# Delta layer of a perceiver block: inverses in 64x64 quarters, out_w folded into the value weights, lr as a value column

## Chip, cores and metric

One NeuronCore of a Trainium2 chip runs the whole kernel. The metric is device time in microseconds, the median of several executions. Times below are on the axis of one profiled execution and count from the start of its span.

## The reference, cut to what matters

The layer is a cross-attention of 256 latents on 4096 context tokens, then the block below, then a mixture of eight experts. Only the delta layer is changed. N is 1, T = C = 256.

```python
def delta(x, gates_w, gates_b, lr_w, lr_b, out_w, out_b):
    qkv = x @ gates_w + gates_b
    q, k, v = jnp.split(qkv, 3, axis=-1)
    lr = x @ lr_w + lr_b
    k = k / jnp.linalg.norm(k, axis=-1, keepdims=True)
    K = jnp.tril(jnp.einsum('ntc,nsc->nts', k, k), k=-1)
    A = K + jnp.eye(T, dtype=x.dtype)
    u = jax.scipy.linalg.solve_triangular(A, v, lower=True)
    score = jnp.einsum('nsk,ntk->nst', q, k)
    y = jnp.einsum('nst,ntv->nsv', score, lr * u)
    return y @ out_w + out_b

x = x + delta(layernorm(x, dn_g, dn_b), gates_w, gates_b, lr_w, lr_b, out_w, out_b)
x = x + mlp(layernorm(x, mn_g, mn_b), w1, b1, w2, b2)
```

## The kernel before

The kernel is written out per engine: each engine has its own list of instructions in a fixed order (`block.sync`, `block.gpsimd`, `block.scalar`, `block.vector`, `block.tensor`), and semaphores with counted waits join them. Nothing reorders the work: an instruction that waits holds up all that stand behind it on its engine. Everything in the delta layer is float32 in tiles of 128 partitions; each float32 product appears in the profile as two passes with a weight load each.

The attention ends with `weighted_values`. TensorE (PE) then turns the attention output (`turn`, line 1561), multiplies it by the output weights (`by_token`, line 1564), and, while DVE and POOL compute the layer norm, fills the time with `keep_clock`, products of constants into a bank that nobody reads (lines 1560 and 1567). Then come keys (`kT`), queries (`qT`), the Gram matrix of the keys and the values.

The 256 tokens are two blocks of 128 (index b). For each, the inverse of its unit lower triangular matrix is built by doubling. `X` is the inverse so far, `XT` its transpose. Level 0 inverts blocks of two tokens directly (lines 1109 and 1113 on DVE). Each further level n joins neighbouring blocks of size s = 2, 4, ... 64: PE computes `bT[n]`, the Gram matrix masked to the corners of that level, times `X` (line 1604); DVE scales the result by the inverse squared lengths into `T1` (line 1128); PE computes `XT` times `T1` (line 1611) and `T1` times `XT` (line 1614); DVE subtracts them from `X` and `XT` (lines 1133 and 1137). The masks (`level`, `upper`) are loaded by SP into free room of `R`, and POOL multiplies them with the Gram matrix (line 549). There are six such levels (NLEV - 1), each with one product per block and step. Between the first and the second product of a level PE does other work (`between`): values, the learning rates `lr`, scores.

The solve follows: u of block 0 (line 1618), its effect on block 1 by the off-diagonal part of the Gram matrix (line 1620), a correction on DVE (line 1152), u of block 1 (line 1628), then y transposed from u and the scores, which ACT scaled by lr (lines 1625 and 1631), an evacuation by ACT and DVE, and the product with out_w (line 1635). DVE adds the result to the residual (line 1160) and the MLP's layer norm begins; `keep_clock(22)` fills PE's time (line 1636). The MLP and the experts follow.

POOL's only work in the chain of the layer norm is the power that gives 1/sqrt (line 463).

Of the kernel before, what the change touches and what calls it, by code (L numbers as in the profile page):

```python
# [12 lines left out]
ALU = mybir.AluOpType  # L13
# [62 lines left out]
NLEV = 7  # L76

# [8 lines left out]
def perceiver_layer(nc, x, ctx, ctxT, mask, wkvT, wqT, wlkvT, woT, gates, lrw, outw, w1, w2, gateT, wi, wo,  # L86
                    rows, cols, cols_ctx, consts, levels, key_ones, out):
    with ExitStack() as stack:
# [48 lines left out]
        eps_c = sb("eps_c", [P, 1])  # L137
        gt_sb = sb("gt_sb", [P, 2, E])
# [18 lines left out]
        def level_pair(h):  # L157
            return per_head_room[:, h, 2 * IT * C:2 * IT * C + 2 * P]

        def level(n):  # L160
            return level_pair(n // 2)[:, (n % 2) * P:(n % 2 + 1) * P]

        lower1 = level(0)

        def upper(n):
            return level(n + 1)
# [8 lines left out]
        S = sb("S", [P, 13248])  # L175
# [7 lines left out]
        wl = two(take(2 * 512))  # L183
        bw = take(512)
# [22 lines left out]
        wo_at = two(S[:, 3584:3584 + 2 * C])  # L207
# [19 lines left out]
        DELTA_W = pos[0]  # L227
        assert DELTA_W <= 8448
# [6 lines left out]
        vd = two(take(H2 * C))  # L235
        vs = two(take(H2 * C))
        score = two(take(H2 * T))
        yT = two(take(H2 * T))
# [4 lines left out]
        gram = v(take(3 * P), "p (b n) -> p b n", b=3)  # L243
        bT = v(take((NLEV - 1) * 2 * P), "p (l b n) -> p l b n", l=NLEV - 1, b=2)
        X = two(take(2 * P))
        XT = two(take(2 * P))
        T1 = two(take(2 * P))
        lv = two(take(2 * P))
# [103 lines left out]
        def _(sp):  # L352
# [73 lines left out]
            for h in range(HEADS):  # L426
                sp.wait_ge(sem("pv_done"), (h + 1) * NPAIR)
                sp.dma_start(level_pair(h), levels[:, 2 * h * P:2 * (h + 1) * P]).then_inc(sem("levels_in"), 16)
# [21 lines left out]
        def _(pool):  # L450
# [94 lines left out]
            pool.tensor_tensor(res2, xx, row2("out_b"), ALU.add).then_inc(sem("bias_added"), 1)  # L545
            pool.wait_ge(sem("gram_sb"), 1)
            pool.wait_ge(sem("levels_in"), 16 * HEADS)
            for n in range(NLEV - 1):
                pool.tensor_tensor(bT[:, n], gram[:, 0:3:2, :], upper(n + 1).unsqueeze(1).to_broadcast([P, 2, P]),
                                   ALU.mult).then_inc(sem("bT_ready"), 1)  # L550
                if n == 0:
                    power(R_KEY)
# [16 lines left out]
        def _(act):  # L569
# [9 lines left out]
            act.wait_ge(sem("ident_in"), 16)  # L579
            act.activation(id16[:], ident, ACT.Copy).then_inc(sem("id16_done"), 1)  # L580
# [129 lines left out]

            evac(oT[:, 0], bank[6][:, 0:T], "oT_mm", 1, "rowsT0_done")

# [6 lines left out]
            evac(gram[:, 2], bank[1][:, 0:P], "gram_mm", 2, "gram11_sb")  # L719
            act.wait_ge(sem("diag00"), 1)  # L720
# [1109 lines left out]
```

## Time and profile before

| | us |
|---|---|
| median of 3 runs (277.22 to 278.54) | 277.54 |
| the profiled execution | 278.15 |
| its span, first to last instruction | 276.0 |
| PE busy | 247.7 (90%) |
| DVE busy | 169.9 (62%) |
| ACT busy | 159.4 (58%) |
| POOL busy | 131.3 (48%) |

The profiled execution's own time has 2.15 us around the span. Busy shares are means over the stages: context and keys to about 90 us, attention to 163 us, delta layer from there to 200 us, MLP to 210 us, experts to the end. A PE that is busy by the record is not PE at its peak, since products are pipelined and their ends are modelled; the `keep_clock` products count as busy too. "Chain of waits" is the profile's list of the work that ended last, followed back from the last instruction.

### The profile page before, as it was taken

To read this page: it belongs to the slowest core of one execution; us is meant where nothing else is said; L and a number is where in the kernel's file an instruction comes from. 1 tells how busy PE (TensorE), PEld (TensorE's weight loads), DVE (VectorE), ACT (ScalarE), POOL (GpSimd) and SP (SyncE) were. 2 spreads that over 40 slices of the span, in tenths; PEclk is the share of its full clock that TensorE was granted. 3 is DMA by queue.
4 is the path that set the end of the run, shared out by engine and by line. 5 is a ranking of instruction groups with operands and counts; after the bars stand their busy time and mean duration, and the time that the engine had idled before them with its cause. 6 is when DMAs were issued, how large, how long until landed. Compare 5 with 4: busy or idle time off the path is not lost.

```text
span 276.0 us, 6393 instructions
## 1 busy us (share of the span) xinstructions
PE 247.7 (90%) x2329; PEld 188.3 (68%) x2329; DVE 169.9 (62%) x486; ACT 159.4 (58%) x312; POOL 131.3 (48%) x133
## 2 busy tenths in 40 slices
PE   7897789999997899999998978998789999999984
PEld 5675577777785688998887756787557734555552
DVE  3858588878878888898863246567357537222102
ACT  1156989999987799999999930211010323233211
POOL 2106899998974477878988833440022300000000
PEclk9999999999999999999999999999999999999999
DMA  6998967775221997450904629950000004087501
GB/s 119 219 215 170 251 168 187 199 193 126 39 42 25 289 392 318 141 188 7 316 7 132 194 66 373 411 236 4 0 0 2 0 2 152 7 299 269 189 0 38
DMA packets 35062, 41.28 MB, mean 150 GB/s; under 512 B 2904, under 2 KB 31320, under 8 KB 34904
## 3 DMA queue, kind: packets, MB, share of 16 engines
q1 hardware_dynamic: 34168, 40.26, 48.8%
q10 hardware_dynamic: 868, 0.66, 1.1%
q8 instruction: 17, 0.28, 0.4%
q14 instruction: 9, 0.07, 0.1%
HBM read 38.53 MB, written 0.26 MB: 141 GB/s over the span
## 4 chain that ended last, share of the span: by engine, by line
PE 46%; DVE 14%; ACT 12%; POOL 8%; issue 7%; DMA 1%; POOLq 0%; DVEq 0%; ACTq 0%
PE banks L1309 8%; PE banks L1741 7%; PE banks L1702 5%; ACT S L696 4%; POOL S L484 4%; PE banks L1515 4%; PE banks L1413 4%; PE banks L1489 3%; PE banks L1490 3%; POOL R L495 3%; PE banks L1323 3%; ACT banks L704 2%; PE banks L1518 2%; DVE S L939 1%; ACT S L624 1%
## 5 line engine op out<-in xcount | busy, mean ns | idle before, releaser
L532 POOL TENSOR_TENSOR S<-S 128x768 f16<-128x768 f32 (+1 forms) x34 | 54.8, 1614 | 15.0 <-ACT S L700 15.0
L939 DVE TENSOR_REDUCE S<-banks 128x2 f32<-128x512 f32 (+1 forms) x68 | 46.0, 683 | 3.1 <-PE banks L1413 1.6
L696 ACT ACTIVATE S<-banks 128x1024 f16<-128x1024 f32 x34 | 35.3, 1038 | 3.7 <-PE banks L1490 3.2
L1489 PE MATMUL banks<-S,R 66*128 66x256 f16 x136 | 32.0, 272 | 2.4 <-DVE S L1037 1.5
L1490 PE MATMUL banks<-S,R 128*128 128x256 f16 x136 | 32.1, 273 | 0.0
L1515 PE MATMUL banks<-R,S 128*128 128x129 f16 x272 | 28.2, 220 | 1.5 <-POOL S L532 1.0
L1309 PE MATMUL banks<-S 128*128 128x256 f32 (+3 forms) x112 | 25.6, 374 | 4.0 <-DVE S L1082 1.9
L700 ACT ACTIVATE S<-banks 128x768 f32<-128x768 f32 (+1 forms) x34 | 27.4, 807 | 0.0
L1518 PE MATMUL banks<-R,S 128*128 128x65 f16 x272 | 27.2, 192 | 0.0
L1413 PE MATMUL banks<-R,S 66*128 66x256 f16 (+1 forms) x134 | 25.3, 272 | 1.2 <-DMA R<-R 1.1
L1515 PEld LDWEIGHTS banks<-R,S 128*128 128x128 f16 x272 | 24.1, 97 | 3.1 <-POOL S L532 1.5
L1037 DVE TENSOR_TENSOR S<-banks,S 128x256 f16<-128x256 f32 (+1 forms) x34 | 14.9, 440 | 17.1 <-ACT banks L704 12.6
L1309 PEld LDWEIGHTS banks<-S 128*128 128x128 f32 (+1 forms) x112 | 18.4, 176 | 9.2 <-ACT S L584 3.5
L484 POOL TENSOR_TENSOR S<-S 128x256 f16<-128x256 f32 x32 | 20.8, 671 | 7.7 <-ACT S L617 7.5
L1518 PEld LDWEIGHTS banks<-R,S 128*128 128x128 f16 x272 | 24.0, 97 | 0.3
L1316 PE MATMUL banks<-S 64*128 64x256 f32 x192 | 23.2, 386 | 1.1 <-DMA S<-in_ctxT_dram 1.1
L463 POOL TENSOR_TENSOR rstd<-var_eps,mhalf 128x2 f32<-128x2 f32 x7 | 5.5, 795 | 39.2 <-DVE var_eps L813 33.1
L584 ACT ACTIVATE S<-banks 128x256 f32<-128x256 f32 (+2 forms) x7 | 2.8, 399 | 35.3 <-PE banks L1297 23.5
L1316 PEld LDWEIGHTS banks<-S 64*128 64x128 f32 x192 | 17.9, 187 | 4.7 <-DVE S L862 1.5
L495 POOL TENSOR_TENSOR R<-S,R 128x512 f16<-128x512 f32 (+1 forms) x17 | 19.2, 1127 | 3.8 <-DVE R L994 2.7
L489 POOL TENSOR_TENSOR S<-S,small 128x512 f32<-128x512 f32 x16 | 16.7, 1044 | 6.6 <-DVE small L934 6.6
L1323 PE MATMUL banks<-ones,id 128*128 128x256 f16 x154 | 18.6, 273 | 0.0
(222 smaller groups left out, 504.3 us busy)
## 6 DMA issues: line engine op xcount, KB each, us to landing
R<-in_wo_dram SPq DMA_DIRECT2D x11, 1024.0 KB, 5.9
R<-in_wi_dram SPq DMA_DIRECT2D x6, 1024.0 KB, 12.1
wi_res<-in_wi_dram SPq DMA_DIRECT2D x5, 1024.0 KB, 11.6
S<-in_ctxT_dram SPq DMA_DIRECT2D x16, 192.0 KB, 4.3
R<-R SPq DMA_DIRECT2D x16, 128.0 KB, 2.5
S<-in_ctx_dram SPq DMA_DIRECT2D x8, 192.0 KB, 5.5
R<-in_ctxT_dram SPq DMA_DIRECT2D x8, 192.0 KB, 3.6
wi_res<-in_ctxT_dram SPq DMA_DIRECT2D x8, 192.0 KB, 4.6
```

Source lines behind the costliest of these rows:

```text
L484: ins = pool.tensor_tensor(k16[:, s, t, :, DH:2 * DH], a, k16[:, s, t, :, 0:DH], ALU.subtract)
L495: pool.tensor_tensor(room[:, :, :, VL:VL + DH], v(v32[:, s], "p t (h d) -> p t h d", h=HEADS), room[:, :, :, 0:DH], ALU.subtract).then_inc ...
L532: pool.tensor_tensor(p_lo[:, k % PV_RING, 0:n], prob[:, k % PROB_RING, 0:n], p_hi[:, k % PV_RING, 0:n], ALU.subtract).then_inc(sem("plo0_d ...
L696: act.activation(p_hi[:, k % PV_RING], both, ACT.Exp, scale=1.0 / (RANGE * RANGE)).then_inc(sem("exp_high"), 1)
L939: dve.tensor_reduce(pmax[:, :, bass.ds(i, 1)], v(bank[banks + s], "p (a k) -> p a k", a=2), AX.X, ALU.max).then_inc(sem("max_done"), 1)
L1309: ins = pe.matmul(dst, lhsT[k], rhs[k], start=k == 0, stop=k == n - 1)
L1316: ins = pe.matmul(dst[l], stationary[half, k], moving[half, k], start=k == 0, stop=k == NCK - 1)
L1413: ins = pe.matmul(bank[banks + s][:, a * T:(a + 1) * T], qT_max[0:KR, h, a * P:(a + 1) * P], keyA[0:KR, h, bass.ds(i * PAIR, PAIR)], start ...
L1489: pe.matmul(into[:, t * T:(t + 1) * T], keyA[0:KR, h, at], qT_exp[0:KR, h], start=True, stop=False)
L1490: ins = pe.matmul(into[:, t * T:(t + 1) * T], keyB[:, h, at], qT_hh[:, h], start=False, stop=True)
L1515: pe.matmul(bank[4 + h % 2][:, a * VD:a * VD + VL + DH], p_hi[:, s, at], values[:, 0:VL + DH], start=i == 0 and t == 0 and a == 0, stop=la ...
L1518: ins = pe.matmul(bank[4 + h % 2][:, a * VD:a * VD + VL], p_lo[:, s, at], values[:, 0:VL], start=False, stop=last, skip_group_check=True)
```

## The change

Four things are changed, all in the delta layer and just ahead of it.

- out_w is folded into the value part of the gate weights: PE transposes that part and its bias (`gvT`, at the end of the attention), multiplies by out_w, and ACT stores the product as `gvf` with bias `bvf`. The solve then gives u already multiplied by out_w, the product of scores and u is the output (`token_mm`) with tokens on the partitions, and y transposed, its evacuations and the product with out_w are gone.
- lr becomes column 257 of the values: `gvf` and `bvf` have C + 1 columns, and the separate products and the addition for lr are gone.
- The inverses are built in four diagonal blocks of 64 (Q) in place of two of 128. Two of them lie in partitions 0 to 63 and two in 64 to 127, so `X`, `XT` and `T1` are [128, 2, 64]. A level's step on PE is four products of 64x64 (`by_quarters`), each with weights, moving operand and result in one half of the partitions; a step on DVE is one instruction for all. Five levels are done so; a last step joins two quarters to each block through `corner`, into `XTf`, full size. The Gram matrix is computed in the parts that are needed, into one bank.
- The effect of block 0 on block 1 is precomputed: `WT`, the off-diagonal part (`cross`) times the second inverse, which is evacuated by ACT, so u of block 1 is one accumulation of two products. The scores of block 1 come before those of block 0, split over the levels (`score_part`).

`keep_clock` counts change: 12 to 6 and 22 to 7 ahead of the layer, 2 in each level, 22 to 31 behind it. Tiles in `S` move by a few columns. Below are the added lines; the removed ones are in the functions above.

```diff
@@ -425,7 +436,11 @@
+                if h < 2:
+                    mine = (slice(2, 6), slice(0, 7, 6))[h]
+                    for i in quarter:
+                        sp.dma_start(spare_room(h, (4, 2)[h])[i], v(levels, "p (l c) -> p l c", c=P)[i, mine, i]
+                                     ).then_inc(sem("levels_in"), 16)
...
@@ -543,10 +558,12 @@
+            pool.wait_ge(sem("levels_in"), 64)
+            pool.wait_ge(sem("id16_done"), 1)
+            pool.tensor_tensor(signed, ident_q[:], lower1, ALU.subtract).then_inc(sem("signed_ready"), 1)
...
+            for n in range(NLEV - 2):
+                pool.tensor_tensor(bT[:, n], gram, upper(n).unsqueeze(1).to_broadcast([P, 2, Q]),
                                    ALU.mult).then_inc(sem("bT_ready"), 1)
...
@@ -577,6 +594,8 @@
+            for i in quarter:
+                act.activation(ident_q[i], ident[i, i], ACT.Copy)
...
@@ -708,7 +727,18 @@
+            act.wait_ge(sem("fold_mm"), 1)
+            for m in range(2):
+                ins = act.activation(gvT[m], bank[m][:, 0:C + P], ACT.Copy)
+            ins.then_inc(sem("fold_done"), 1)
...
+            act.wait_ge(sem("tables_in"), 80)
+            act.activation(bvf[:, C:C + 1], row("lr_b"), ACT.Copy)
+            act.activation(gvf[:, :, C], lrw_sb[:], ACT.Copy)
+            act.wait_ge(sem("fold_mm"), 2)
+            for m in range(2):
+                act.activation(gvf[:, m, 0:C], bank[6 + m][:, 0:C], ACT.Copy)
+            act.activation(bvf[:, 0:C], bank[6][:, C:2 * C], ACT.Copy).then_inc(sem("fold_done"), 1)
...
@@ -716,24 +746,26 @@
+            act.wait_ge(sem("diag_taken"), 1)
+            act.activation(gram, two(bank[1][:, 0:T])[:, :, 0:Q], ACT.Copy).then_inc(sem("gram_sb"), 1)
+            act.activation(corner[0:Q], two(bank[1][0:Q, 0:T])[:, :, Q:P], ACT.Copy).then_inc(sem("gram_sb"), 1)
...
                                ).then_inc(sem("qT_done"), 1)
+            act.wait_ge(sem("neg_done"), 1)
+            act.wait_ge(sem("gram_mm"), 2)
+            act.activation(cross, bank[5][:, 0:P], ACT.Copy, scale=neg_len2[:, 1:2]).then_inc(sem("gram_sb"), 1)
...
+                act.activation(vs[:, a], vd[:, a, 0:C], ACT.Copy, scale=rstd[:, 2 * R_KEY + a:2 * R_KEY + a + 1]
                                ).then_inc(sem("vs_ready"), 1)
...
+            for a in (1, 0):
+                act.wait_ge(sem("score_mm"), 2 - a)
+                act.activation(score[:, a], bank[3 - a][:, 0:T], ACT.Copy, scale=vd[:, a, C:C + 1]
                                ).then_inc(sem("score_done"), 1)
...
+            evac(WT, bank[5][:, 0:P], "u_mm", 2, "wt_done")
...
@@ -1095,64 +1127,53 @@
+            dve.memset(XTf[Q:P, :, 0:Q], 0.0)
+            own = two(bank[1][:, 0:T])[:, :, 0:Q]
...
+            dve.wait_ge(sem("id16_done"), 1)
+            link(dve.tensor_tensor(lv, own, ident_q[:].unsqueeze(1).to_broadcast([P, 2, Q]), ALU.mult), "diag_taken")
...
+            dve.wait_ge(sem("signed_ready"), 1)
+            dve.wait_ge(sem("gram_sb"), 2)
             for b in range(2):
...
+                ins = dve.scalar_tensor_tensor(X[:, b], own[:, b], inv_len2[:, b:b + 1], signed, ALU.mult, ALU.mult)
+            ins.then_inc(sem("x_next"), 1)
...
+            dve.wait_ge(sem("xtt_mm"), 1)
+            dve.tensor_copy(v(XT, "p b n -> p (b n)"), bank[6][:, 0:P]).then_inc(sem("xt_next"), 1)
...
+                dve.wait_ge(sem("fold_done"), 2)
+                dve.tensor_tensor(vd[:, a], bank[2 + a][:, 0:C + 1], bvf, ALU.add
                                   ).then_inc(sem("vd_ready"), 1)
...
+            t1_at, xx_at, xt_at = (two(bank[n][:, 0:P]) for n in (0, 4, 6))
+            scale = inv_len2.unsqueeze(2).to_broadcast([P, 2, Q])
+            for n in range(NLEV - 2):
+                dve.wait_ge(sem("t1_mm"), n + 1)
+                dve.tensor_tensor(T1, t1_at, scale, ALU.mult).then_inc(sem("t1_done"), 1)
+                dve.wait_ge(sem("xx_mm"), n + 1)
+                dve.tensor_tensor(X, X, xx_at, ALU.subtract).then_inc(sem("x_next"), 1)
+                dve.wait_ge(sem("xtt_mm"), n + 2)
+                if n < NLEV - 3:
+                    dve.tensor_tensor(XT, XT, xt_at, ALU.subtract).then_inc(sem("xt_next"), 1)
+                else:
+                    for i in quarter:
+                        ins = dve.tensor_tensor(XTf[i, :, i], XT[i], xt_at[i], ALU.subtract)
+                    ins.then_inc(sem("xt_next"), 1)
...
+                if n == 2:
...
+            dve.wait_ge(sem("t1_mm"), NLEV - 1)
+            dve.tensor_tensor(T1[Q:P], t1_at[Q:P], scale[Q:P], ALU.mult).then_inc(sem("t1_done"), 1)
+            dve.wait_ge(sem("xtt_mm"), NLEV)
+            dve.tensor_scalar(XTf[0:Q, :, Q:P], xt_at[0:Q], -1.0, None, ALU.mult).then_inc(sem("xt_next"), 1)
...
+            evac(u[:, 1], bank[6][:, 0:C], "u_mm", 3, "u_done")
...
@@ -1557,83 +1578,120 @@
+            pe.wait_ge(sem("delta_weights_in"), 80)
+            pe.wait_ge(sem("tables_in"), 80)
+            pe.wait_ge(sem("exp_done"), DUOS - 1)
+            pe.wait_ge(sem("plo1_done"), DUOS - 1)
+            for m in range(2):
+                mine = slice(m * P, (m + 1) * P)
+                for k in range(2):
+                    pe.transpose(bank[m][:, k * P:(k + 1) * P], gw[:, k, 2 * C + m * P:2 * C + (m + 1) * P], ident)
+                ins = pe.transpose(bank[m][:, C:C + P], row("gates_bv")[:, mine], ident)
+            ins.then_inc(sem("fold_mm"), 1)
+            keep_clock(6, bank[2])
...
+            pe.wait_ge(sem("fold_done"), 1)
...
+            for k in range(2):
+                product(bank[6 + k][:, 0:C], [gvT[m][:, k * P:(k + 1) * P] for m in range(2)],
+                        [ow[:, m] for m in range(2)])
+            product(bank[6][:, C:2 * C], [gvT[m][:, C:C + P] for m in range(2)], [ow[:, m] for m in range(2)]
+                    ).then_inc(sem("fold_mm"), 1)
+            keep_clock(7, bank[4])
...
+            pe.wait_ge(sem("fold_done"), 2)
...
+            for b in range(2):
+                for k in range(2):
+                    for i, n in ((0, P), (1, Q)):
+                        at = b * P + i * Q
+                        ins = pe.matmul(bank[1][quarter[i], b * P:b * P + n], kT[:, k, at:at + Q], kT[:, k, at:at + n],
+                                        start=k == 0, stop=k == 1, skip_group_check=True)
+            ins.then_inc(sem("gram_mm"), 1)
...
+            by_token((bank[2], bank[3]), nT, gvf, "v_mm", (0,))
+            pe.wait_ge(sem("qT_done"), 1)
+            pe.wait_ge(sem("x_next"), 1)
             for b in range(2):
...
+                for i in quarter:
+                    ins = pe.matmul(bank[6][i, b * Q:(b + 1) * Q], X[i, b], ident_q[i], start=True, stop=True)
+            ins.then_inc(sem("xtt_mm"), 1)
+            def by_quarters(dst, stationary, moving):
+                for b in range(2):
+                    for i in quarter:
+                        ins = pe.matmul(dst[i, b * Q:(b + 1) * Q], stationary[i, b], moving[i, b], start=True, stop=True)
+                return ins
+            def values_part(k):
+                return pe.matmul(bank[3][:, 0:C + 1], nT[:, k, P:T], gvf[:, k], start=k == 0, stop=k == 1)
+            def score_part(a, k):
+                if k == 0:
+                    pe.wait_ge(sem("vd_ready"), 2 - a)
+                    pe.wait_ge(sem("qT_done"), 2)
+                return pe.matmul(bank[3 - a][:, 0:T], kT[:, k, a * P:(a + 1) * P], qT[:, k], start=k == 0, stop=k == 1)
...
                 if n == 0:
...
+                    product(bank[5][:, 0:P], [kT[:, k, P:T] for k in range(2)], [kT[:, k, 0:P] for k in range(2)]
+                            ).then_inc(sem("gram_mm"), 1)
                 if n == 1:
...
+                    values_part(0)
+                if n == 2:
+                    values_part(1).then_inc(sem("v_mm"), 1)
+                if n == 3:
+                    score_part(1, 0)
+                if n == 4:
+                    score_part(1, 1).then_inc(sem("score_mm"), 1)
+            for n in range(NLEV - 2):
...
+                pe.wait_ge(sem("x_next"), n + 1)
+                by_quarters(bank[0], bT[:, n], X).then_inc(sem("t1_mm"), 1)
...
+                pe.wait_ge(sem("t1_done"), n + 1)
+                pe.wait_ge(sem("xt_next"), n + 1)
+                by_quarters(bank[4], XT, T1).then_inc(sem("xx_mm"), 1)
+                by_quarters(bank[6], T1, XT).then_inc(sem("xtt_mm"), 1)
+                keep_clock(2, bank[1])
+            pe.wait_ge(sem("x_next"), NLEV - 1)
+            low, high = quarter
+            for b in range(2):
+                ins = pe.matmul(bank[0][high, b * Q:(b + 1) * Q], corner[low, b], X[low, b], start=True, stop=True)
+            ins.then_inc(sem("t1_mm"), 1)
+            score_part(0, 0)
+            pe.wait_ge(sem("t1_done"), NLEV - 1)
+            pe.wait_ge(sem("xt_next"), NLEV - 1)
+            for b in range(2):
+                ins = pe.matmul(bank[6][low, b * Q:(b + 1) * Q], T1[high, b], XTf[high, b, high], start=True, stop=True)
+            ins.then_inc(sem("xtt_mm"), 1)
+            score_part(0, 1).then_inc(sem("score_mm"), 1)
+            pe.wait_ge(sem("xt_next"), NLEV)
+            pe.wait_ge(sem("vs_ready"), 1)
+            pe.matmul(bank[4][:, 0:C], XTf[:, 0], vs[:, 0], start=True, stop=True).then_inc(sem("u_mm"), 1)
+            pe.wait_ge(sem("gram_sb"), 3)
+            pe.matmul(bank[5][:, 0:P], cross, XTf[:, 1], start=True, stop=True).then_inc(sem("u_mm"), 1)
...
+            pe.matmul(bank[6][:, 0:C], XTf[:, 1], vs[:, 1], start=True, stop=False)
+            pe.wait_ge(sem("wt_done"), 1)
...
+            pe.matmul(bank[6][:, 0:C], WT, u[:, 0], start=False, stop=True).then_inc(sem("u_mm"), 1)
...
             for a in range(2):
...
+                pe.matmul(bank[a][:, 0:C], score[:, 0, a * P:(a + 1) * P], u[:, 0], start=True, stop=False)
...
             for a in range(2):
...
+                pe.matmul(bank[a][:, 0:C], score[:, 1, a * P:(a + 1) * P], u[:, 1], start=False, stop=True
+                          ).then_inc(sem("token_mm"), 1)
+            keep_clock(31, bank[4])
```

## Rows read from the trace of the kernel before

**Rows 1.** The page: busy us, share of the span, instructions; clock in 40 slices.
```profile
PE 247.7 (90%) x2329; PEld 188.3 (68%) x2329; DVE 169.9 (62%) x486; ACT 159.4 (58%) x312; POOL 131.3 (48%) x133
...
PEclk9999999999999999999999999999999999999999
```

**Rows 2.** Windows: us; PE, PEld, DVE, ACT, POOL busy (count); PEclk, DMA share, GB/s.
```profile
178.00:193.10 15.10, 13.20 (x89) 11.43 (x89) 10.84 (x41) 1.96 (x4) 4.35 (x6) 1.00 0.37 148
193.10:199.82 6.72, 5.08 (x20) 3.40 (x21) 1.90 (x5) 0.38 (x1) 0.00 (x0) 1.00 0.00 0
```

**Rows 3.** Chain of waits from 170 us on: start, us, what.
```profile
176.00 0.30 DVE S L1102
...
176.32 0.43 DVE var_eps L1103
...
177.64 1.04 DVE S L1113 x2
...
178.72 0.49 PE banks L1604 x2
...
193.07 0.71 PE banks L1618 x2
...
199.82 0.44 DVE S L1160
...
203.58 0.85 PE banks L1297 x4
...
236.55 3.60 PE banks L1741 x32
```

**Rows 4.** Timeline (start, us, engine, line) and groups (busy, mean ns), delta layer.
```profile
164.95 1.97 PE L1309 MATMUL banks<-S 128*128 128x256 f32 x8 [0.63 <-ACT S L584]
...
179.98 0.75 PE L1611 MATMUL banks<-S 128*128 128x128 f32 x4
...
182.86 0.69 PE L1611 MATMUL banks<-S 128*128 128x128 f32 x4
...
190.94 0.61 PE L1604 MATMUL banks<-S 128*128 128x128 f32 x4
...
L1309 PE MATMUL banks<-S 128*128 128x256 f32 x44 | 10.9, 388 | 1.5 <-DVE S L1082 1.2 <-DVE S L1122 0.2
L1604 PE MATMUL banks<-S 128*128 128x128 f32 x24 | 4.1, 287 | 0.3 <-DVE S L1113 0.2
```

**Rows 5.** Timeline where 64-row or 64-column weights meet 128-wide ones.
```profile
61.30 0.60 PE L1316 MATMUL banks<-S,wi_res 64*128 64x256 f32 x4
...
61.83 0.62 PE L1405 MATMUL banks<-id,S 128*128 128x128 f16 x8
...
242.56 1.03 PE L1702 MATMUL banks<-R,S 128*64 128x512 f32 x4
...
243.52 0.61 PE L1753 MATMUL banks<-S 128*128 128x256 f16 x4
```

**Rows 6.** Timeline from the end of the attention to the first masked Gram matrix.
```profile
162.30 1.47 PE L1323 MATMUL banks<-ones,id 128*128 128x256 f16 x12
...
163.61 0.70 PE L1297 MATMUL banks<-cst,S 128*128 128x128 f32 x4
...
164.35 0.38 ACT L584 ACTIVATE S<-banks 128x256 f32<-128x256 f32 x1 [3.63 <-PE banks L1297]
...
166.75 2.56 PE L1323 MATMUL banks<-ones,id 128*128 128x256 f16 x22
...
170.00 0.84 PE L1297 MATMUL banks<-cst,S 128*128 128x128 f32 x4 [0.69 <-DVE S L822]
...
170.88 0.38 ACT L584 ACTIVATE S<-banks 128x256 f32<-128x256 f32 x1 [6.14 <-PE banks L1297]
...
176.32 0.73 POOL L549 TENSOR_TENSOR S<-S,R 128x256 f32<-128x256 f32 x1 [4.15 <-ACT S L721]
```

More of the change, by code:

```diff
@@ L76 @@
 NLEV = 7
+Q = P // 2
 C_ID = 0
@@ L137, in perceiver_layer @@
         eps_c = sb("eps_c", [P, 1])
+        ident_q = sb("ident_q", [P, Q])
+        quarter = (slice(0, Q), slice(Q, P))
         gt_sb = sb("gt_sb", [P, 2, E])
@@ L183, in perceiver_layer @@
         wl = two(take(2 * 512))
+        BW_AT = pos[0]
         bw = take(512)
@@ L226, in perceiver_layer @@
         w2_sb = two(take(2 * C))
-        DELTA_W = pos[0]
-        assert DELTA_W <= 8448
+        gvf = two(take(2 * (C + 1)))
+        assert pos[0] <= WO_AT
+        pos[0] = WO_AT + 2 * C
+        bvf = take(C + 1)
+        gvT = [take(C + P), region(S, KEY_STAGE + PROB_RING * POOL_LO + PV_RING * WIDE)[0](C + P)]
+        assert pos[0] <= BW_AT + C
         x1 = two(take(H2 * C))
@@ L234, in perceiver_layer @@
         qT = two(take(H2 * T))
-        vd = two(take(H2 * C))
+        vd = two(take(H2 * (C + 1)))
         vs = two(take(H2 * C))
         score = two(take(H2 * T))
-        yT = two(take(H2 * T))
+        WT = take(P)
         u = two(take(H2 * C))
@@ L242, in perceiver_layer @@
         hm = two(take(H2 * T))
[L243 to L248, printed above, removed]
+        cross = take(P)
+        gram = two(take(2 * Q))
+        corner = two(take(2 * Q))
+        bT = v(take((NLEV - 2) * 2 * Q), "p (l b n) -> p l b n", l=NLEV - 2, b=2)
+        X = two(take(2 * Q))
+        XT = two(take(2 * Q))
+        XTf = two(take(2 * P))
+        T1 = two(take(2 * Q))
+        lv = two(take(2 * Q))
+        signed = take(Q)
         x2 = xbuf
@@ L1586, in between @@
             def between(n):
                 if n == 0:
-                    by_token((bank[2], bank[3]), nT, gw[:, :, 2 * C:3 * C], "v_mm", (1,))
+                    product(bank[5][:, 0:P], [kT[:, k, P:T] for k in range(2)], [kT[:, k, 0:P] for k in range(2)]
+                            ).then_inc(sem("gram_mm"), 1)
                 if n == 1:
-                    pe.wait_ge(sem("tables_in"), 80)
-                    pe.wait_ge(sem("vd_ready"), 1)
-                    for a in range(2):
-                        ins = product(bank[2][:, C + a:C + a + 1], [nT[:, k, a * P:(a + 1) * P] for k in range(2)],
-                                      [lrw_sb[:, k:k + 1] for k in range(2)])
@@ L1595, in between @@
-                    ins.then_inc(sem("lr_mm"), 1)
-                if n in (2, 3):
-                    pe.wait_ge(sem("vd_ready"), 2) if n == 2 else pe.wait_ge(sem("lr_ready"), 1)
-                    by_channel((bank[3], bank[2]), qT, kT, "score_mm", (n - 2,))
-            for n in range(NLEV - 1):
+                    values_part(0)
[5 more added lines that the diff above has]
+                    score_part(1, 1).then_inc(sem("score_mm"), 1)
@@ L1613, in _ @@
-                for b in range(2):
-                    pe.matmul(bank[6 + b][:, 0:P], T1[:, b], XT[:, b], start=True, stop=True
-                              ).then_inc(sem("xtt_mm"), 1)
-            pe.wait_ge(sem("xt_next"), 2 * NLEV - 1)
+                pe.wait_ge(sem("t1_done"), n + 1)
[3 more added lines that the diff above has]
+                keep_clock(2, bank[1])
```

105 lines of the change are left out of this document (8 added, 97 removed).

## The prediction

> **What bounds the kernel now.** I read the page first. TensorE (PE) is busy for 247.7 of 276.0 us and its granted clock stays at 1.00, the 2.4 GHz level, in all 40 slices [rows 1, 2]. That average hides stages with different limits, so I read next the busy time by stretch: in the delta layer DVE is busy for 10.8 us of 15.1 beside PE's 13.2, and in the stretch after it PE waits again [rows 2]. Third, the chain of waits, which decides: from 176 to 200 us it alternates between PE and DVE [rows 3]. This is a recursion in which each step needs the one before, with little to overlap it, so nearly every hop lies on the path. ACT, POOL and DMA appear in it only in single links. So what the change is worth is read from hops on this chain, and everything behind 199.82 us should move as a whole: the MLP and the experts depend on the delta layer's output, and no load is on the way any more, DMA's share being 0.00 from 193.1 us to 199.82 [rows 2].
>
> The delta layer's chain has three parts, which I price one by one: up to the first level product (its second block starts at 178.72), the levels (to 193.07) and the solve with the output (to 199.82, where the first addition on DVE starts) [rows 3].
>
> **Prices.** A float32 product is two passes. Eight 256-column passes take 1.97 us with 0.39 for one, so they follow at (1.97-0.39)/7 = 0.226; four 128-column passes take 0.61 with 0.29 for one, at (0.61-0.29)/3 = 0.107 [rows 4]. Pace goes with the columns, so I estimate 0.057 for 64 columns (half of 0.113, half again of 0.226). A DVE operation of 128 x 128 with one side in PSUM takes 0.30 [rows 3]; handing over, as the gaps between links of the chain show, some 0.02 to 0.04.
> Products whose weights fill only part of the array run side by side: the expert products with 64-column weights take 3.60 us for 32 passes of 256 columns, 0.1125 each, half of 0.226 [rows 3]. Going from one tile form to another costs the overlap: the transposes after the 64-row products begin at 61.83 while those end at 61.90, and the 128-wide products after 64-column ones at 243.52 against 243.59, so a new form starts some 0.07 ahead of the end of the old one [rows 5]. Products of one form overlap by latency less pace, 0.29-0.107 = 0.18.
>
> **One quarter burst, q.** by_quarters issues four 64x64 products, 8 passes. Bounds: 4 x 0.057 = 0.23 if the two diagonal tiles run side by side, 8 x 0.057 = 0.46 if they go one after another, 8 x 0.107 = 0.86 if a narrow pass is not shorter than a 128-column one. The trace has no pass of 64 float32 columns and no product of a quarter tile. The nearest rows (64-row and 64-column tiles, both paired) speak for the low end, but short passes leave fixed costs bare: I take the middle of the first two, 0.35. Its result comes q+0.18 after its start.
> Row tiles: the rows show 64-row pairs that write two different banks, and 64-column pairs (full rows) that share one [rows 5]; by_quarters pairs two row tiles in one bank, which no row shows. The Trainium skill, TensorEngine Tiling (Array Packing), section Restrictions and Gotchas, says that different row tiles cannot access the same PSUM bank at once. By that rule q would be 0.46; it is a rival below.
>
> **Part 1, ahead of the levels.** Fold: PE loses keep_clock(12) and gets 6 transposes (0.13 each by four in 0.70) and keep_clock(6) (0.11 each: 22 in 2.56 against 12 in 1.47): 0.78+0.66 = 1.44 against 12 x 0.11 = 1.31, so the attention output is turned some 0.15 later [rows 6]. ACT's two evacuations for it (384 columns, some 0.5 each, by 0.38 for 256) lie between 163.3 and 164.3, before its next one at 164.35. Then 12 fold passes (2.7 us) and keep_clock(7) (0.77) replace keep_clock(22) (2.56): they begin at about 166.7 and end at 170.2, and the turn that they precede began at 170.00 and is itself 0.15 later [rows 6]; three more ACT evacuations of 0.38 end at 170.75 against 170.88. All are hidden with 0.1 us to spare; without that cover up to 1.0. Behind the new wait for the fold in PE's queue stand the query product and the Gram product. I charge 0.15, range 0 to 1.0. SP issues four level loads as before, of smaller pieces, long ahead, and POOL's `signed` and ACT's small copies lie in idle time: nothing, and nothing in front of them on the chain.
> Gram: 16 narrow passes, paired, some 0.9 us, against 8 wide and 4 half-wide, 1.3 (if not paired, 1.35). Diagonals: before, DVE waited for ACT between the two multiplications (176.00), and needed T1 twice and then X twice, 178.68 being the end of X [rows 3]. Now one multiplication (0.30), a reduction (0.3; 0.43 now for twice the elements [rows 3]), a reciprocal (0.2) and two half-size X (0.25 each): X is ready at about 176.6. But PE is later: Gram from 174.17, a change of form, then 8 passes of 0.226 for queries and values: 177.05. The transposes of X take one q. First level product at 177.40 instead of 178.72: **1.3 us gained**. POOL's first bT (0.73 now, half as large then [rows 6]) is there before it, at 176.4.
>
> **Part 2, the levels.** PE does q, a filler, then two bursts, then keep_clock(2). The filler starts 0.07 before the first burst ends, and two 256-column passes take 0.70 [rows 3]; the next burst starts 0.07 before that ends, at q+0.18-0.07+0.70-0.07 = q+0.74. DVE's T1 (ready at q+0.6) is hidden behind it. Two bursts (2q+0.18) and keep_clock (0.38 for two, with 0.07 off at either side) make **a level 3q+1.16**, 2.21 at q = 0.35; DVE's X, ready 0.15 earlier, is hidden too. Five levels: 11.05. The corner step has two products at half a burst each, a filler between and two short DVE operations: some 1.77. Sum 12.8, against 193.07-178.72 = 14.35 for six levels now, the first two of which stand 2.9 apart [rows 3, 4]. **1.5 us gained.** XT and the values lie on DVE behind X; if the 0.3 us cover of keep_clock were gone, they would cost nothing yet, as the next burst that needs XT comes 1.1 us into the level.
>
> **Part 3, solve and output.** Before: u0, DVE, Gram times u0, DVE, u1, DVE, y, DVE, out_w, 6.75 us [rows 3]. Now u0 (0.71), DVE (0.42, about the addition of 0.44 at 199.82), WT times u0 (0.71), DVE (0.42), and the last product (0.71) [rows 3]: with hand-overs 3.1, and PE is 0.2 late because four passes of the first half of the output (0.9) stand before the second: 3.3. The WT evacuation on ACT (0.3, ready near 1.15 after the start) runs beside u0's on DVE. **3.45 us gained.** keep_clock(31) (3.4 to 3.5) ends about 0.2 before the turn, which comes 3.76 behind the first addition [rows 3]; hidden, at worst 0.3.
>
> **Sum.** 1.3+1.5+3.45 = 6.3 us. The profiled execution took 278.15 (276.0 span, 2.15 around it): 271.85. The median of the runs is 0.6 lower at 277.54, so 271.2.
> What q is worth: five levels of 3q, the transposes and the corner, 17q. The gain is gone at q = 0.35+6.3/17 = 0.72, or 0.09 per pass.
>
> **Rivals.**
> (a) The two tiles run fully side by side, q = 0.23: 17 x 0.12 = 2.0 less, 269.2. For it: the paired rows; against it: the short passes.
> (b) The tiles of a pair follow each other, by the bank rule cited above or for another reason, q = 0.46: 1.9 more, 273.1. For it: a pairing that no row shows.
> (c) Slower: a narrow pass is not shorter than a 128-column one, so q = 0.86, a level takes 3.74, and the burst becomes the bound: 17 x 0.51 = 8.7 more, 279.9. Against it: every pace in the trace goes with the columns. It decides from 0.09 us per pass on.
> (d) The clock falls to its 1.2 GHz level in the levels. Each pass doubles: 5 x (1.05+0.43+0.22) = 8.5 more, 279.7. For it: nothing in this trace, which never shows that level. Against it: PE would keep passes in flight for nearly all of a level, and the clock stood at 1.00 through a stretch where PE was busy for 76% [rows 2].
> (e) The change brings nothing: the fold costs its full 1 us (0.85 more), start and levels are no shorter than before (2.8 more) and a late WT takes 2 of the gain behind them: 276.9.
>
> **How the numbers follow.** Forecast 271.2: 0.50 (its own range 270 to 272.5); (a) 0.15; (b) 0.22; (c) 0.05; (d) 0.03; (e) 0.05. The range takes in (a), (b) with up to 1 us of lost cover in front, and leaves (c) to (e) out: 268.5 to 274.5. About 0.5%, 1.4 us, is what a measurement of this kernel can tell from no change. Faster 0.87, same 0.06, slower 0.07.
>
> **What would show it.** The distance of level bursts in the timeline (2.2 forecast, 1.85 for a, 2.5 for b, 3.7 for c); the starts of a pair's passes, 0.06 apart or nearly together; the first addition of the output at about 193.5; the turn after the fold at 170.1; and the granted clock at 1.00. A clock below that, a PE that waits for the fold, or levels longer than 3.2 us would make the prediction wrong.

## The result and the profile after

| | before | after |
|---|---|---|
| median | 278.04 (277.22 to 278.62) | 270.37 (268.85 to 270.54) |
| profiled execution | 278.15 | 270.36 |
| its span | 276.0 | 268.6 |

Four executions each on one chip; the ratio is 0.970, with a 95% interval of 0.965 to 0.975: 7.7 us faster. The page of after, busy us, share and instructions, and the granted clock in 40 slices [rows 1]:

```profile
PE 245.4 (91%) x2409; PEld 185.3 (69%) x2409; DVE 163.0 (61%) x464; ACT 162.0 (60%) x322; POOL 129.2 (48%) x133
...
PEclk9999999999999999999999999999999999999998
```

PE's busy time falls by only 2.3 us, while the span falls by 7.4: what went away is waiting. The stretches that answer to [rows 2], first level product to solve and solve to first addition:

```profile
176.40:187.94 11.54, 11.54 (x162) 7.75 (x158) 5.83 (x21) 1.85 (x4) 2.40 (x5) 1.00 0.50 195
187.94:191.34 3.40, 3.40 (x18) 2.75 (x17) 0.85 (x3) 0.75 (x2) 0.00 (x0) 1.00 0.00 0
```

PE now shows as busy for all of both, at a granted clock of 1.00, and DVE for half of the first (5.83 of 11.54, where it had 10.84 of 15.10 [rows 2]). The chain of waits (start, us, what), which alternated between PE and DVE before [rows 3]:

```profile
159.72 0.97 DVE S L1069
...
176.23 0.38 PE banks L1623 x8
...
178.42 0.38 PE banks L1630 x8
178.80 0.63 PE banks L1634 x2
179.43 0.61 PE banks L1630 x16
180.04 0.33 PE banks L1344 x2
180.36 0.38 PE banks L1630 x8
...
188.20 0.45 PE banks L1679 x2
188.64 0.22 PE banks L1681 x2
188.87 0.43 PE banks L1683 x2
189.30 0.63 PE banks L1686 x2
189.93 0.86 PE banks L1689 x4
190.80 0.86 PE banks L1692 x4
...
241.33 8.06 DMA R<-in_wi_dram
...
249.43 1.94 PE banks L1749 x8
```

From 176 to 191 us there is no DVE hop left on it: a level is 0.38 for the burst of T1 (L1630 x8), 0.63 for the filler (L1634), 0.61 for the double burst (x16) and 0.33 for keep_clock (L1344), 1.94 in all, and each begins where the one ahead ends.

**Where the time went.** In the trace of before, the attention's last subtraction on DVE (line 1037) starts at 160.75; in that of after (line 1069) at 159.72. From these marks:

| | before | after | gained |
|---|---|---|---|
| start to the subtraction | 160.75 | 159.72 | 1.03 |
| to the first level product | 17.97 | 16.72 | 1.25 |
| the levels | 14.35 | 11.50 | 2.85 |
| solve to first addition | 6.75 | 3.40 | 3.35 |
| first addition to the end | 76.18 | 77.26 | -1.08 |
| span | 276.0 | 268.6 | 7.40 |

The first level product is at 178.72 before [rows 3] and at 176.44 after (before, it is that of the second block, which the chain waits for; the first block's is at 178.08), the solve starts at 193.07 and 187.94 (there with the weight load of its first product), the first addition at 199.82 and 191.34. The three middle rows, 7.45 us, are the delta layer. The first and the last row are not, and nearly cancel; the experiments show what they are. The loss at the end is in the chain above: the load of the third late expert weight, issued at 241.33, lands 8.06 us later, and its product (L1749) waits for it.

### The profile page after: what moved, and what is told of

Same layout as the page of the kernel before. It is cut to its first block, busy times and chain, and to the rows that moved or that the text cites. A ratio compares the mean times of both kernels' runs of the same rounds, so it can differ in the third digit from the quotient of the medians.

```text
span 268.6 us, 6536 instructions
## 1 busy us (share of the span) xinstructions
PE 245.4 (91%) x2409; PEld 185.3 (69%) x2409; DVE 163.0 (61%) x464; ACT 162.0 (60%) x322; POOL 129.2 (48%) x133
## 4 chain that ended last, share of the span: by engine, by line
PE 47%; ACT 13%; DVE 10%; POOL 8%; issue 7%; DMA 4%; POOLq 0%; SPq 0%; DVEq 0%; ACTq 0%
PE banks L1330 6%; PE banks L1799 5%; PE banks L1344 4%; ACT S L715 4%; PE banks L1760 4%; POOL S L499 4%; PE banks L1536 4%; PE banks L1434 4%; PE banks L1510 3%; PE banks L1511 3%; DMA R<-in_wi_dram 3%; POOL R L510 3%; ACT banks L723 2%; PE banks L1539 2%; PE banks L1630 2%
## 5 line engine op out<-in xcount | busy, mean ns | idle before, releaser
L715 ACT ACTIVATE S<-banks 128x1024 f16<-128x1024 f32 x34 | 35.3, 1037 | 3.7 <-PE banks L1511 3.2
L1330 PE MATMUL banks<-S 128*128 128x256 f32 (+4 forms) x100 | 22.6, 372 | 3.1 <-DVE S L1114 1.9
L1330 PEld LDWEIGHTS banks<-S 128*128 128x128 f32 (+1 forms) x100 | 16.5, 175 | 7.7 <-ACT S L603 2.5
L1344 PE MATMUL banks<-ones,id 128*128 128x256 f16 x152 | 19.2, 273 | 0.0
L1799 PE MATMUL banks<-R,S 128*64 128x256 f32 x160 | 18.4, 382 | 0.0
```

The source lines that it names most:

```text
L715: act.activation(p_hi[:, k % PV_RING], both, ACT.Exp, scale=1.0 / (RANGE * RANGE)).then_inc(sem("exp_high"), 1)
L1330: ins = pe.matmul(dst, lhsT[k], rhs[k], start=k == 0, stop=k == n - 1)
L1799: ins = pe.matmul(bank[p % 2][at:at + W, 0:C], hT[:, p % 2, i, at:at + W], wo_of(e)[:, i], start=i == 0, stop=i == IT - 1)
```

## The experiments

Each was run beside the kernel before. Of every profiled execution four marks are read: the attention's last subtraction, the first addition, the distance from one level to the next, and the end.

| run | median, us | ratio (95%) | subtraction at | to first addition | level | addition to end |
|---|---|---|---|---|---|---|
| before | 278.04 | | 160.75 | 39.07 | | 76.18 |
| after | 270.37 | 0.970 (0.965 to 0.975) | 159.72 | 31.62 | 1.94 | 77.26 |
| after again | 270.85 | 0.974 (0.971 to 0.977) | 160.80 | 31.63 | 1.94 | 76.57 |
| no keep_clock in levels | 270.64 | 0.972 (0.969 to 0.976) | 160.34 | 31.50 | 1.94 | 77.46 |
| filler last | 270.56 | 0.974 (0.971 to 0.977) | 159.99 | 32.32 | 2.09 | 76.19 |
| tile after tile | 270.95 | 0.974 (0.971 to 0.977) | 160.22 | 31.93 | 2.00 | 77.25 |
| input weights first | 270.16 | 0.971 (0.966 to 0.976) | 159.75 | 31.61 | 1.94 | 76.14 |
| fillers split | 270.57 | 0.971 (0.967 to 0.975) | 159.91 | 31.24 | 1.87 | 77.65 |
| both of these | 269.58 | 0.969 (0.965 to 0.972) | 159.19 | 31.24 | 1.87 | 76.17 |
| no fold | 272.51 | 0.981 (0.978 to 0.985) | 159.91 | 33.81 | 1.94 | 76.18 |
| no WT | 271.98 | 0.979 (0.975 to 0.983) | 160.36 | 33.26 | 1.94 | 76.18 |
| before, thinner fillers | 276.06 | 0.993 (0.990 to 0.996) | 159.86 | 37.39 | about 2.1 | 76.15 |

The code ahead of the subtraction does the same work in all of them, but for small copies and the loads of the masks, yet the subtraction starts anywhere from 159.19 to 160.80. Medians that differ by less than a microsecond are therefore told apart here by the stretches, not by the totals.

**The changed kernel once more.** No edit.

> The changed kernel once more, unchanged. Two pieces of the first comparison lie outside the delta layer: the attention ended 1.0 us earlier, and the wait for the third late expert weight cost 1.0 us. Theory: both come from transfers whose times vary from execution to execution, so in this execution either may be gone, while the delta layer repeats to 0.1 us (level distance 1.94, 26.9 us from the last value product of the attention to the first addition of the output on DVE). Rival: both belong to the change (moved tiles, other loads) and repeat: the attention's last subtraction at 159.7, the wait at the third late weight 0.8 us again.

The middle repeats within 0.01 us (31.63 against 31.62; the 26.9 us named above was a misreading of where that stretch begins). The two pieces outside it moved: the subtraction starts 1.08 later than in the first profile, and there is no wait for the third late weight. The chain there:

```profile
241.23 0.15 issue
241.38 3.65 PE banks L1760 x16
...
246.47 3.60 PE banks L1799 x32
250.08 1.72 PE banks L1749 x8
```

So the 1.03 gained ahead and at least most of the 1.08 lost behind belong to the execution and not to the change. The end's 76.57 is some 0.4 over the other runs without that wait. It lies at the second late weight, whose load took 7.3 us where it took 6.8 in the first profile: its product (L1760) starts 0.15 late and takes 3.65 where it took 3.43 in runs in which nothing was waited for.

**Is keep_clock in the levels needed, and what does it cost?**

```diff
                 by_quarters(bank[6], T1, XT).then_inc(sem("xtt_mm"), 1)
-                keep_clock(2, bank[1])
```

> keep_clock(2) is taken out of the five levels. Theory (a level is bound by its filler and by hand-overs, the two extra products fill DVE's subtraction): the next burst starts when X is ready, 0.1 us earlier per level, 0.5 us in all, level distance 1.84, granted clock 1.00. Rival (the clock falls without them): passes in levels take about double, level distance 2.5 to 3.5, several us slower. Second rival (change of tile form costs more than thought): 0.2 us or more gained per level.

The level stays at 1.94, and the clock at its upper level through the levels. The gain that was hoped for did not come, and the timeline shows why: PE, with nothing to do, now waits for DVE's X (line 1158).

```profile
178.97 0.45 PE L1630 MATMUL banks<-S 64*64 64x64 f32 x8 [0.25 <-DVE S L1158]
179.34 0.70 PE L1634 MATMUL banks<-S 128*128 128x257 f32 x2
179.97 0.68 PE L1630 MATMUL banks<-S 64*64 64x64 f32 x16
180.91 0.45 PE L1630 MATMUL banks<-S 64*64 64x64 f32 x8 [0.25 <-DVE S L1158]
```

keep_clock fills the time in which X comes back; in the levels it costs no more than the 0.12 us by which the middle is shorter without it (31.50 against 31.62), and no run here shows that it is needed.

**Where the filler stands.** It goes behind the double burst, in place of keep_clock.

```diff
                 by_quarters(bank[0], bT[:, n], X).then_inc(sem("t1_mm"), 1)
-                between(n)
...
-                keep_clock(2, bank[1])
+                between(n)
```

> The level's other work (Gram part, values, scores) moves from behind the first burst to the end of the level, in the place of keep_clock(2); the addition of the second values moves one level later. Theory (a change of tile form waits for the products before it): the second burst starts when T1 is ready, 0.15 us earlier, but the next level's first burst waits for a whole filler, 0.63 in place of 0.31: level distance about 2.1 in place of 1.94, 0.8 us slower in all. Rival (no cost at a change of form): distance about 1.75, 1 us faster.

The level took 2.09, 0.15 more and as expected, and from subtraction to first addition it was 0.70 more, five levels of it. The chain has its DVE hop back (T1, line 1156) where the filler covered it before:

```profile
178.83 0.40 PE banks L1630 x8
179.23 0.02 issue
179.25 0.30 DVE S L1156
179.55 0.04 issue
179.60 0.68 PE banks L1630 x16
180.28 0.63 PE banks L1634 x2
180.91 0.40 PE banks L1630 x8
```

The median doesn't show it: it is 0.19 above after's, and the profiled execution had no wait for the third weight.

**Do the two tiles run side by side?** First by the order in which a burst issues its four products: both of the lower tile, then both of the upper.

```diff
-                for b in range(2):
-                    for i in quarter:
+                for i in quarter:
+                    for b in range(2):
```

> In every burst the two products of the low tile come before the two of the high tile, where low and high alternated. Same work. Theory (neighbouring products on the two diagonal tiles run side by side, 8 passes in 0.23 us): a burst now takes nearly the time of unpaired passes, 0.35 to 0.46, so three bursts per level and five levels cost 17 times 0.12 to 0.23, 2.0 to 3.9 us more, level distance 2.3 to 2.6. Rival (a narrow pass just takes 0.029 us, paired or not): nothing changes, distance 1.94.

The level took 2.00, not the 2.3 or more that was expected of an order in which no neighbours can be paired: a burst took 0.46 (0.45 before), a double burst 0.73 (0.68). Eight passes one after the other at the 0.057 measured next would need 7 x 0.057 + 0.22 = 0.62. The tiles overlap even with four passes of one tile ahead of the other's in program order. The starts of single passes in the trace agree: 178.94, 178.96, 179.05, 179.06, 179.11, 179.12, 179.17 and 179.18 here, and 178.35, 178.35, 178.45, 178.46, 178.51, 178.52, 178.57 and 178.58 in after, in pairs 0.01 apart either way; the trace doesn't say which tile each of them is on. So order proves nothing about pairing, and the pace was measured by itself, in one execution: 64 passes each with the two tiles in one bank (L1630), in a bank each (L1700), and all on one tile (L1708), put behind the last product of the delta layer. Their results are read by nobody.

```diff
+            for n in range(8):
+                by_quarters(bank[4], bT[:, n % 5], X)
...
+            for n in range(8):
+                one_bank_each(bT[:, n % 5], X)
...
+            for n in range(8):
+                one_tile(bT[:, n % 5], X)
...
```

> Ahead of keep_clock(31), in PE's idle stretch behind the delta layer, stand products into banks that nobody reads, as a direct measure: 8 bursts by quarters into one bank (64 passes), 8 bursts with the low tile into one bank and the high tile into another (64 passes), 8 bursts with all four products on the low tile (64 passes), then four times a burst and one 128-wide keep_clock product. Theory (diagonal tiles run side by side; 0.057 per pass of one tile): 0.029 per pass in the first and second stretch, 1.9 us each, and 0.057 in the third, 3.7 us; each change of form starts 0.07 before the end of what precedes it. Rival (row tiles cannot share a PSUM bank at once): first stretch 3.7 us, second 1.9. Second rival (passes of 64 columns take 0.029 on any tile): 1.9 us in all three.

The weight loads in the timeline, one for each pass:

```profile
191.89 1.94 PEld L1630 LDWEIGHTS banks<-S 64*64 64x64 f32 x64 [0.33 <-issue]
...
193.75 1.95 PEld L1700 LDWEIGHTS banks<-S 64*64 64x64 f32 x64
...
195.62 3.81 PEld L1708 LDWEIGHTS banks<-S 64*64 64x64 f32 x64
...
199.29 0.37 PEld L1630 LDWEIGHTS banks<-S 64*64 64x64 f32 x8
```

From start to start: (193.75-191.89)/64 = 0.029 per pass in one bank, (195.62-193.75)/64 = 0.029 in two, (199.29-195.62)/64 = 0.057 on one tile. The granted clock is 1.00 in all three. The tiles run fully side by side, and sharing a bank costs them nothing. A burst of eight passes is q = 8 x 0.029 = 0.23. In the last stretch, bursts and keep_clock products in turn, each form begins 0.06 to 0.07 before the end of the one ahead, as expected.

**The wait at the end.** SP issues the three late input weights ahead of the late output weights, where each output weight, waiting for PE, stood ahead of the next input weight.

```diff
                              ).then_inc(wi_sem(X_WI[k]), 16)
+            for k in range(NX):
+                ex = sp.value_load(exid[0:1, k:k + 1], min_val=0, max_val=E - 1)
                 sp.wait_ge(sem("pair_mm"), X_WO[k] // 2 + 1)
```

> SP issues the three late expert input weights one after another as their slots come free, and the output weights after them; before, each input weight stood behind the wait for an output weight's slot. Theory (the 1.0 us lost behind the delta layer is a transfer whose 8 us no longer fit into the 7.3 us between its issue and its use, in some executions): the third late product starts without a wait for its weights, the stretch from the first addition of the delta output to the end is 76.2 us in every execution, 0 to 1 us faster than the changed kernel. Rival (the wait only moves to an output weight): still 77.2.

The third weight's load is issued at 223.3 instead of 241.3, the wait is gone, and first addition to end takes 76.14. The median of 270.16 can't be told from after's. The loss of 1.1 to 1.5 us stood in four of the profiled executions with the old order (after, no keep_clock, tile after tile, fillers split: 77.25 to 77.65). PE stands idle there for 0.26 to 1.29 us ahead of the third late product, and in tile after tile for 0.39 ahead of the second too. In the rest the third weight is waited for by no more than the 0.2 of the kernel before. What decides it is the load's own time: it is issued 50.0 us behind the first addition in before as in after, its product could start some 7.3 us later, and it took 8.06 to 8.52 us where it was waited for and 6.6 to 7.0 in the other runs of the table with the old order. With the new order it took 8.8, with 25 us between issue and use. Why the load's time differs is left open.

**A shorter level, and both together.** The fillers are cut in halves, the second of which takes keep_clock's place; the second addition to the values on DVE moves a level later. Then the same with the input weights first.

```diff
-                between(n)
+                between(n, 0)
...
-                keep_clock(2, bank[1])
+                between(n, 1)
```

> The level's other work is cut into halves of 128 columns; one half stands between the bursts as before, the other in the place of keep_clock(2). Theory (a level is T1's way plus X's way; the 256-column filler overhangs T1's way by 0.2 us, and X's way hides 0.3): the second burst starts 0.77 after the first in place of 1.00, level distance 1.70 in place of 1.94, 1.0 to 1.2 us faster than the changed kernel. Rival (each added change of form costs as much as the halves save): 1.94, no change.

> Both of the former two edits together. Theory: the gains add, 1.0 to 2.0 us below the changed kernel, 268.7 to 269.7 us, ratio to the kernel before some 0.967. Rival (the experts take the shorter levels back in waits for weights): no better than the better one alone.

The level fell to 1.87, not to 1.70: a half filler takes 0.42 in the chain, not half of 0.63.

```profile
178.52 0.38 PE banks L1630 x8
178.90 0.42 PE banks L1635 x2
179.32 0.66 PE banks L1630 x16
179.97 0.42 PE banks L1635 x2
```

Two 128-column passes in the timeline last 0.49, and the next form begins 0.07 before their end, so each stay between two bursts costs some 0.2 beyond its passes (2 x 0.107 = 0.21). The Trainium skill, TensorEngine Tiling (Array Packing), section Key Properties, says that a change of tiling mode drains TensorE. These 0.2 agree with it. The middle gains 0.38 us, in both runs alike. With the end's wait gone too the median was 269.58 and the ratio 0.969, the lowest here, though its interval overlaps with after's. Beside this run the kernel before took 278.72, beside after 278.04, so the ratios say more than the 0.8 between the medians.

**The fold alone undone.** Values without out_w, y transposed, its evacuations and the product with out_w are back, and the fold's work ahead of the layer is out.

```diff
-                pe.matmul(bank[a][:, 0:C], score[:, 0, a * P:(a + 1) * P], u[:, 0], start=True, stop=False)
+                pe.matmul(bank[6 + a][:, 0:T], u[:, 0, a * P:(a + 1) * P], score[:, 0], start=True, stop=False)
...
+            moved("rowsT*_done", 2)
+            by_token((bank[0], bank[1]), nrm, ow, "token_mm")
```

> The changed kernel with only the fold of out_w undone: values go in unmultiplied, y is computed transposed, evacuated by ACT and DVE and multiplied by out_w as before the change; keep_clock counts 12, 22 and 22 as before. Theory (the fold takes one evacuation and one product off the path and hides its own work in PE's idle time): from u of block 1 to the first addition 2.85 us in place of 0.95, 1.9 us slower than the changed kernel in that part; the stretch from the attention's last subtraction to the first level burst stays at 16.7. Rival (the fold's products cost in front what they save behind): that stretch is 0.5 to 1 us shorter without them.

From the first solve product to the first addition it took 193.72-188.44 = 5.28, against 191.34-188.20 = 3.14 with the fold (both starts as on the chain, where the product ahead ends): 2.14 back. From u of block 1 to the first addition it took 193.72-190.63 = 3.09 in place of 0.95, the same 2.14, where 1.9 was expected.

```profile
188.44 0.45 PE banks L1662 x2
...
189.54 0.63 PE banks L1669 x2
190.18 0.86 PE banks L1672 x4
191.04 0.88 PE banks L1675 x4
...
191.94 0.44 DVE S L1110
...
192.52 1.12 PE banks L1327 x4
...
193.72 0.44 DVE S L1178
```

The last evacuation (L1110) and the product with out_w (L1327) follow the u products one after another. In front nothing came back: from the subtraction to the first level burst it took 176.68-159.91 = 16.77, against 16.72 with the fold. The fold's own work is hidden.

**WT alone undone.** The effect of block 0 on block 1 goes by a product with u, a correction on DVE and a second solve product again.

```diff
-            pe.matmul(bank[6][:, 0:C], XTf[:, 1], vs[:, 1], start=True, stop=False)
-            pe.matmul(bank[6][:, 0:C], WT, u[:, 0], start=False, stop=True).then_inc(sem("u_mm"), 1)
+            pe.matmul(bank[5][:, 0:C], cross, u[:, 0], start=True, stop=True).then_inc(sem("u_mm"), 1)
...
+            pe.matmul(bank[6][:, 0:C], XTf[:, 1], vs[:, 1], start=True, stop=True).then_inc(sem("u_mm"), 1)
```

> The changed kernel with only the precomputed WT undone: u of block 0 is multiplied by the off-diagonal Gram part, DVE corrects the values of block 1, then u of block 1 is computed, as before the change. Theory (WT takes one product and one DVE step off the path): from u of block 0 on DVE to the end of u of block 1 on DVE 2.6 us in place of 1.3, 1.3 us slower in that part. Rival (ACT's evacuation of WT costs what it saves): under 0.5 us slower.

From the end of one u evacuation to that of the other it took 192.42-189.77 = 2.65, against 190.39-189.10 = 1.29: 1.36 us back, as expected, and 1.64 up to the first addition.

**Quarters, or only thinner fillers?** The levels of before had whole products of values, lr and scores between their two steps in the first four levels. Here the kernel before keeps its 128-wide inverses, and each of its six levels gets one such product; lr is its bias alone (the lr products are left out).

```diff
-                if n == 0:
-                    by_token((bank[2], bank[3]), nT, gw[:, :, 2 * C:3 * C], "v_mm", (1,))
...
+                if n < 2:
+                    ins = pe.matmul(bank[3][:, 0:C], nT[:, n, P:T], gw[:, n, 2 * C:3 * C], start=n == 0, stop=n == 1)
```

> The kernel before the change, 128x128 inverses as they were, but with the other work of the levels spread thinly, one product (two passes) per level as in the changed kernel. The products for lr are left out: lr is its bias alone, so the output lacks that part. Theory (the levels became shorter because their other work became thinner and DVE's steps fewer; quarters as such save little, as a level with no other work stood 1.76 apart before): level distance about 1.95, the stretch from the first level product to the first product of the solve 11.7 to 12.2 us in place of 14.35, 2 us or more faster than the kernel before. Rival (the quarters make the levels shorter): 13.4 us or more, under 1 us faster.

From the first level product (177.83) to the solve (190.49) it took 12.66, against 14.35 in before: 1.69 less. That lies between what the theory allowed (12.2) and what its rival did (13.4), so both have a share.

```profile
179.08 0.50 PE banks L1610 x2
...
179.61 0.54 DVE S L1133 x2
180.15 0.45 DVE S L1137 x2
180.60 0.34 DVE S L1122
180.94 0.27 DVE S L1128
...
181.25 0.50 PE banks L1610 x2
```

Of the 2.85 us that the levels gained, about 1.7 is less work between their steps, with lr out of the way, and about 1.15, the remainder if the two add up, the quarters themselves with their merged DVE steps. Quarters beside the old, thicker products were not run, nor was lr as a column alone, so this split is argued from a difference. The rows show what 128-wide blocks leave bare: 0.54 (X), 0.45 (XT), 0.34 and 0.27 (T1) on DVE in a row, as X, XT and T1 take two instructions each; the 0.34 (L1122) is the addition to the values, which the changed kernel has too, but not on the chain.

## Why the forecast held, and where it was off

- **Part 1, 1.3 us forecast, 1.25 measured.** The turn ahead of the levels begins at 169.07, 9.35 behind the subtraction where it was 9.25 [rows 6]: 0.1 late, charged at 0.15. Undoing the fold gained nothing in front. That the sum fits within 0.05 is in part luck: the transposes of X begin 0.14 later than said (16.44 behind the subtraction, not 16.30) and take 0.28 to the first level product, not 0.35.
- **Part 2, 1.5 forecast, 2.85 measured.** The step that failed is the size of one quarter burst: q was put at 0.35, the middle between two tiles side by side and one behind the other, because short passes might leave fixed costs bare. In a stream they don't: 0.029 a pass, q = 0.23. The structure held. The formula 3q+1.16 gives 1.85 at this q against 1.94 measured, and the corner took 1.81 against 1.77. The missing 0.09 a level is in the bursts: in the trace the second pair of passes starts 0.11 behind the first, where the next follow at 0.06, and a level has two such beginnings (its single and its double burst). So q at 0.35 made five levels 5 x 3 x 0.12 = 1.8 us too long and the beginnings that were left out 0.45 too short; the difference of 1.35 is the error of this part. That X, T1 and XT would hide behind PE was right; taking keep_clock away or moving the filler brought the DVE hop back.
- **Part 3, 3.45 forecast, 3.35 measured.** Fold and WT undone singly give back 2.1 and 1.6, together 0.4 more than the part, so the two don't simply add up. keep_clock(31) ends at 195.05 before the turn at 195.09, hidden by 0.04 where 0.2 was said.
- **"Everything behind 199.82 us should move as a whole"** missed in the profiled execution: a load took 1.08 us of it back. The view that was read for it, DMA's share ahead of the first addition, could not tell, for the load is issued 50 us later. It is no fixed price of the change, since another execution of the same code doesn't pay it. Whether the change makes it more likely is not shown: of the table's runs with the old order, four of the eight with the changed layer pay it and neither of the two with the layer of before.

The sum of the three parts was 6.3 forecast and 7.45 measured; the medians of the paired runs give 7.7. Nearest was rival (a), with 8.3 us, by its mechanism too: q = 0.23. That the median of 270.37 is nearer to the forecast's 271.2 than to (a)'s 269.2 is partly luck: the median of before, from which both were counted, rose by 0.5 with the fourth execution. Rival (b), pairs in turn because they share a bank, is refuted. The Trainium skill, TensorEngine Tiling (Array Packing), section Restrictions and Gotchas, has different row tiles unable to access one PSUM bank at once. Here two diagonal tiles of 64 x 64, which write different partitions, take 0.029 a pass in one bank and 0.029 in two, so the measurement decides against a price for it in this form. Rival (c) needed 0.09 a pass. For (d) the clock stood at 1.00 through the levels even without keep_clock, and (e) had the fold paid in front, which it isn't.

## What to carry to other kernels

In a recursion that alternates between two engines, first ask what can stand between its steps without being longer than the other engine's answer: here this was worth more (1.7 us) than halving the blocks (1.15, by difference). Fold a product into weights when the folding can lie in an earlier wait; it took 2.1 us off a chain at no cost in front. And when a microsecond is in question, measure stretches between marks of the same work: between two executions of the same code the start of this kernel moved by 1.08 us and its end by 0.69, and over all profiles here the start by 1.6.

## Unexpected on the chip

- Two 64 x 64 tiles run at 0.029 us a pass together and 0.057 alone, and they overlap even when four passes of one stand ahead of the other's in program order (bursts of 0.46 against 0.45).
- Two tiles on different rows write into one PSUM bank at the same pace as into a bank each, 0.029 us a pass.
- A load of 1 MB took from 8.06 to 8.52 us where it was waited for, and 6.6 to 7.0 us at the same place in six other executions, which did not wait for it beyond 0.2 us.
